# Retention's Gram matrix and values made before its heads, and a new order of loads ahead of the second expert layer's tiles

## The diff under test

In layer 1, scores are x_h (Wh Wh^T) k_h^T, so one Gram matrix Wh Wh^T per head replaces the projections of Q and K: the scores use the raw transposed context. The Gram matrices of all heads are made at the start of the cross attention from a second copy of the weight, turned on the host. The values are made with the context tile as the stationary operand, so that they need no transposes: those of heads 2 and 3 inside the cross attention (copied out, stored to HBM and loaded again in the heads), those of heads 0 and 1 between the batches of the layer norm of layer 1, whose loads of the context now stand ahead of the third batch's rows. The heads' loops are unrolled. The layer norm takes the first sum in the buffers of the later gate weight. In the expert tiles, the entry lists of tiles 0 to 7 are issued ahead of the down weights and those of 8 to 15 right behind them, the down products of the tiles 0 to 5 wait for as many experts' down weights as the tile's expert needs, and the clearing of the row buffers is gone.

```diff
@@ cross_attention: sync
+                sp.dma_start(pg.wh[:], pg.dram["wh"][:, 0:HV, :]).then_inc(wh_in, 16)
+                sp.dma_start(wh[:], pg.dram["wh"][:, HV:NH, :]).then_inc(wh_in, 16)
+                sp.dma_start(whT[:], pg.dram["whT"]).then_inc(wh_in, 16)
+                for i in range(NH - HV):
+                    sp.dma_start(cT[i][:], pg.dram["contextT"][HV + i]).then_inc(cT_in[i], 16)
                 for layer in range(2):
                     sp.dma_start(pg.dram[f"list{layer}"], pg.dram[f"unused{layer}"]).then_inc(listed, 16)
                 sp.wait_ge(zeroed, 1)
-                for e in range(2):
-                    for n in range(NT):
-                        sp.dma_start(pg.dram[f"total0_{e}"][n * P:(n + 1) * P, :], zeros[:]).then_inc(listed, 16)
+                def clear(tiles):
+                    for e in range(2):
+                        for n in tiles:
+                            sp.dma_start(pg.dram[f"total0_{e}"][n * P:(n + 1) * P, :], zeros[:]).then_inc(listed, 16)
+                clear(range(TB))
+                for g in range(VALUES):
+                    sp.wait_ge(value_copied, g + 1)
+                    sp.dma_start(pg.dram["vals"][g // TB, :, g % TB, :], v_out[:, g % 2, :]).then_inc(value_stored[g % 2], 16)
+                clear(range(TB, NT))
@@ cross_attention: scalar
+                def copy_values(g):
+                    act.wait_ge(valued, g + 1)
+                    if g < 2:
+                        act.wait_ge(masked, NT)
+                    else:
+                        act.wait_ge(value_stored[g % 2], 16 * (g // 2))
+                    nc.scalar.copy(v_out[:, g % 2, :], bank[4 + g % TB][:]).then_inc(value_copied, 1)
+                act.wait_ge(gram_ready, 1)
+                nc.scalar.copy(pg.gram[:], bank[4][:]).then_inc(gram_copied, 1)
                 act.wait_ge(scale_ready, 1)
                 for b in range(B):
                     four = slice(TB * b, TB * b + TB)
                     multiply_scale(2 * b, c[:, four, :].rearrange("p n d -> p (n d)"), scale[:, 1:2])
+                    if b:
+                        for g in range(2 * b - 2, 2 * b if b < B - 1 else VALUES):
+                            copy_values(g)
                     multiply_scale(2 * b + 1, xh[:, four, :].rearrange("p n d -> p (n d)"), scale[:, 0:1])
@@ cross_attention: tensor
+                def values(i):
+                    pe.wait_ge(cT_in[i], 16)
+                    for t in range(TB):
+                        g = i * TB + t
+                        if g >= TB:
+                            pe.wait_ge(value_copied, g - TB + 1)
+                        for b in range(B):
+                            last = nc.tensor.matmul(bank[4 + t][:, b * HD:(b + 1) * HD],
+                                                    cT[i][:, b * S + t * P:b * S + (t + 1) * P], wh[:, i, :],
+                                                    start=True, stop=True)
+                        last.then_inc(valued, 1)
+                pe.wait_ge(wh_in, 48)
+                for h in range(NH):
+                    last = nc.tensor.matmul(bank[4][:, h * HD:(h + 1) * HD], whT[:, h, :], whT[:, h, :], start=True,
+                                            stop=True)
+                last.then_inc(gram_ready, 1)
+                pe.wait_ge(gram_copied, 1)
+                values(0)
                 for n in range(NT):
                     if n % TB == 0 and n:
                         multiply(n - 1)
+                        if n == (B - 2) * TB:
+                            values(1)
                     turn(n)
@@ layernorm: scalar, behind normalise(b) and copies(b); woven = 3, 3, 2 and 0 value groups
+                    for g in woven[b]:
+                        act.wait_ge(valued, g + 1)
+                        nc.scalar.copy(heads.vals[g // TB][:, g % TB, :], bank[4 + g % TB][:]).then_inc(heads.value_ready, 1)
@@ layernorm: tensor, behind the last transposes of batch n // TB
+                    for g in woven[n // TB] if n % TB == TB - 1 else ():
+                        h, t = g // TB, g % TB
+                        if t == 0:
+                            pe.wait_ge(heads.cT_in[h], 16)
+                        if g >= TB:
+                            pe.wait_ge(heads.value_ready, g - TB + 1)
+                        for b in range(B):
+                            last = nc.tensor.matmul(bank[4 + t][:, b * HD:(b + 1) * HD],
+                                                    heads.cT[h][:, b * S + t * P:b * S + (t + 1) * P], pg.wh[:, h, :],
+                                                    start=True, stop=True)
+                        last.then_inc(valued, 1)
@@ layernorm: sync
                     if b >= 2:
                         sp.wait_ge(summed, TB * (b - 1))
-                    for e, to in enumerate((y[:, b % 2], spare[:, TB * b:TB * b + TB, :])):
+                    if b == 2:
+                        for h in range(HV):
+                            heads.load_context(sp, h)
+                    for e, to in enumerate((first[b % 2], spare[:, TB * b:TB * b + TB, :])):
                         sp.dma_start(to, routed[e][b * S:(b + 1) * S, :].rearrange("(n p) d -> p n d", p=P)
                                      ).then_inc(fetched[b][e], 16)
-                preload(sp)
+                for h in range(HV):
+                    heads.load_decay(sp, h)
@@ route1: vector
+                    nc.vector.tensor_scalar(pg.tile_down[:], te[:], 1.0, None, ALU.add)
@@ expert_tiles1: sync
-                for j in range(4):
-                    load_entries(j)
-                for e in range(E1):
-                    sp.dma_start(down_t[:, e, :], dram["down1"][e].rearrange("p c n -> p (c n)")).then_inc(down_in, 16)
-                for j in range(4, n_tiles):
+                for j in range(2 * LISTS):
+                    if j == LISTS:
+                        for i in range(E1):
+                            sp.dma_start(down_t[:, i, :], dram["down1"][i].rearrange("p c n -> p (c n)")
+                                         ).then_inc(down_in[i], 16)
+                    load_entries(j)
+                for i in range(E1):
+                    sp.wait_ge(down_in[i], 16)
+                    sp.sem_inc(down_landed, 1)
+                for j in range(2 * LISTS, n_tiles):
                     load_entries(j)
@@ expert_tiles1: gpsimd
-                for i in range(ROWS):
-                    nc.gpsimd.memset(rows[i], 0.0).then_inc(cleared, 1)
-                pool.wait_ge(cleared, ROWS)
@@ expert_tiles1: tensor, go_down (WATCHED = 6)
-                    if j == 0:
-                        pe.wait_ge(down_in, 16 * E1)
+                    if j <= WATCHED:
+                        n_loads = E1 if j == WATCHED else pe.value_load(pg.tile_down[0:1, j:j + 1], min_val=1, max_val=E1)
+                        pe.wait_ge(down_landed, n_loads)
+                        pe.sem_inc(found, 1)
@@ retention_heads: sync
             for h in range(2, NH):
-                sp.wait_ge(projected, (h - 1) * 12)
-                sp.wait_ge(weighed, (h - 1) * TB)
-                heads.load(sp, h, h % 2)
+                sp.wait_ge(mixed, (h - 1) * TB)
+                heads.load_context(sp, h)
+                heads.load_decay(sp, h)
+                heads.load_values(sp, h)
@@ retention_heads: tensor
-                pe.wait_ge(head_in[i], (h - i) * 24 + 48)
-                for r in range(12):
-                    pe.wait_ge(drained, h * 12 + r + 1)
-                    b = r % 4
-                    if r < 4:
-                        last = nc.tensor.matmul(bank[b][:], wh[i][:], cT[i][:, b * S:(b + 1) * S],
-                                                start=True, stop=True)
-                    elif r < 8:
-                        last = nc.tensor.matmul(bank[b][:], wh[i][:], xnT[:, h, b * S:(b + 1) * S],
-                                                start=True, stop=True)
-                    else:
-                        for bb in range(B):
-                            t0 = bb * S + b * P
-                            last = nc.tensor.transpose(bank[b][:, bb * HD:(bb + 1) * HD], kT[:, t0:t0 + P], pg.ident)
-                    last.then_inc(projected, 1)
-                pe.wait_ge(drained, h * 12 + 12 + 4)
+                for b in range(B):
+                    pe.wait_ge(drained, h * B + b + 1)
+                    nc.tensor.matmul(bank[b][:], pg.gram[:, h * HD:(h + 1) * HD], xnT[:, h, b * S:(b + 1) * S],
+                                     start=True, stop=True).then_inc(projected, 1)
+                pe.wait_ge(cT_in[i], 16 * (h // 2 + 1))
+                pe.wait_ge(drained, h * B + B + 4)
                 for t in range(TB):
                     pe.wait_ge(o_ready, h * TB + t + 1)
                     for b in range(B):
-                        last = nc.tensor.matmul(bank[4 + t][:, t * P:S], kT[:, b * S + t * P:b * S + t * P + P],
```

(77 more changed lines are left out.)

22 lines of the change are left out of this document (15 added, 7 removed).

## The program it belongs to

```python
# layer 0 cross "attention": batched product of fp8-rounded tensors
out = jnp.einsum('bmk,bkn->bmn', fp8(layernorm(x)), fp8(ctx))        # B=4, M=K=N=512
# ... layer 0: 64 experts, 6 of them per token, and a shared expert ...

# layer 1 retention: x = layernorm(x), k = v = ctx_2048, 4 heads of 128 columns
Q = jnp.einsum('bshd,hde->bshe', xh, Wh)
K = jnp.einsum('bshd,hde->bshe', kh, Wh)
V = jnp.einsum('bshd,hde->bshe', vh, Wh)
scores = jnp.einsum('bshe,bthe->bhst', Q, K) / jnp.sqrt(hd)
A = jnp.maximum(jnp.abs((scores * Dn).sum(axis=0)), 1.0)             # sum over the batch
O = jnp.einsum('hst,bthe->bshe', A, V).reshape(b, s, dim)
Y = (O - mu) / jnp.sqrt(var + GN_EPS) * gn_gamma + gn_beta
x = x + (relu(x @ wg_w) * Y) @ wo_w

# layer 1 experts: 16 experts, 4 per token, and a shared expert
gu = x @ gate_up_proj[e].T                                            # 512 -> 2 * 192
y = silu(g) * u @ down_proj[e].T                                      # 192 -> 512
```

## The kernel as it stood

| what | value |
|---|---|
| median of 3 timed runs | 1627.63 us |
| the profiled execution's own time / its span | 1632.2 / 1630.4 us |
| TensorE busy | 1337.3 us (82%) |
| VectorE / ScalarE / GpSimd busy | 512.3 / 404.3 / 648.7 us |
| mean granted TensorE clock | 0.934 |
| bytes moved by DMA | 273.29 MB |

### Profiler output for the unedited kernel

One profiled execution on the slowest core, in us unless ns is written; L12 is line 12 of the kernel. 1 busy time (PEld: TensorE's weight loads), 2 busy tenths in 40 slices (PEclk: granted clock), 3 DMA queues, 4 the chain that ended last, 5 costly groups with the idle time before them and its releaser, 6 DMA issues. The chain is left out here.

```text
span 1630.4 us, 18946 instructions
## 1 busy us (share of the span) xinstructions
PE 1337.3 (82%) x5733; PEld 809.9 (50%) x5735; DVE 512.3 (31%) x1356; ACT 404.3 (25%) x688; POOL 648.7 (40%) x611
## 2 busy tenths in 40 slices
PE   0147999599999999992499989788766999999997
PEld 0026676254554554540355477666533555555553
DVE  7875763011111111111711176547600111111111
ACT  3632321011111111110543311133102333333332
POOL 4230577333333333322440053216713555555553
PEclk9968999799999999996599999889978999999999
DMA  9106410199999999983521000274155655555644
GB/s 377 74 1 246 168 66 1 38 332 374 366 375 366 369 383 360 380 297 116 222 92 54 13 0 1 94 317 78 34 159 116 99 101 107 98 98 93 106 77 58
DMA packets 91021, 273.29 MB, mean 168 GB/s; under 512 B 26780, under 2 KB 29596, under 8 KB 77360
## 3 DMA queue, kind: packets, MB, share of 16 engines
q1 hardware_dynamic: 60448, 217.90, 36.1%
q0 software_dynamic: 30496, 54.43, 17.9%
HBM read 223.91 MB, written 52.64 MB: 170 GB/s over the span
## 5 line engine op out<-in xcount | busy, mean ns | idle before, releaser
L1680 PE MATMUL bank<-e_gate_up,x_res 128*128 x632 | 218.6, 489 | 2.8 <-ACT x_res L1726 2.8
L1643 POOL DMA_INDIRECT out<-x_res,e_entries x79 | 124.3, 1573 | 165.6 <-ACT x_res L1738 88.4
L1456 PE MATMUL bank<-e_gate_up,e_xT 128*64 128x352 f32 x1024 | 159.8, 464 | 0.7 <-ACT e_xT L1498 0.7
L499 PE MATMUL bank<-r_xnT,s_gate_up 128*128 128x256 f32 (+2 forms) x640 | 153.6, 400 | 8.2 <-DVE x_res L531 7.3
L1700 PE MATMUL bank<-e_down,x_res 96*128 x316 | 150.3, 598 | 1.8 <-DVE x_res L1762 1.8
L1411 POOL DMA_INDIRECT total<-e_y,e_targets x64 | 91.8, 1435 | 148.9 <-ACT e_y L1507 139.1
L1680 PEld LDWEIGHTS bank<-e_gate_up,x_res 128*128 128x128 f32 x632 | 114.4, 191 | 67.4 <-issue 5.2
L499 PEld LDWEIGHTS bank<-r_xnT,s_gate_up 128*128 128x128 f32 (+2 forms) x640 | 116.2, 184 | 41.5 <-issue 12.0
L624 POOL DMA_INDIRECT list<-r_entries,r_slots x96 | 94.6, 986 | 88.1 <-DVE r_entries L847 60.1
L508 PE MATMUL bank<-s_down,s_hT 128*128 128x512 f32 (+2 forms) x256 | 120.9, 613 | 10.2 <-DVE s_hT L526 10.2
L1456 PEld LDWEIGHTS bank<-e_gate_up,e_xT 128*64 128x64 f32 x1024 | 81.9, 138 | 80.9 <-issue 48.8
(11 more groups left out here) (274 smaller groups left out, 1880.3 us busy)
## 6 DMA issues: line engine op xcount, KB each, us to landing
e_gate_up<-in_gate_up SPq DMA_DIRECT2D x64, 1408.0 KB, 9.8
e_down<-in_down SPq DMA_DIRECT2D x32, 1024.0 KB, 12.8
e_down_rest<-in_down_rest SPq DMA_DIRECT2D x32, 384.0 KB, 16.3
e_gate_up<-in_gate_up SPq DMA_DIRECT2D x16, 768.0 KB, 16.3
total<-xa_zeros SPq DMA_DIRECT2D x32, 256.0 KB, 8.8
rows<-r_normed SPq DMA_DIRECT2D x32, 256.0 KB, 3.9
e_down<-in_down SPq DMA_DIRECT2D x16, 384.0 KB, 14.3
x_res<-in_x SPq DMA_DIRECT2D x4, 1024.0 KB, 8.8
```

What stands on the lines that cost most here:

```text
L499: last = nc.tensor.matmul(bank[5 + c % 2][0:w, half * UNIT:(half + 1) * UNIT], self.gate_up[:, k, half * self.width + o:half * self.width ...
L1456: last = nc.tensor.matmul(bank[half][r, 0:W], xT[:, k, r], gate_up[:, i, e, k, half * W:(half + 1) * W], start=(k == 0), stop=(k == KC - 1))
L1643: nc.gpsimd.indirect_dma_start(out=total, out_offset=bass.IndirectOffsetOnAxis(ap=entries[:, j, 0:1], axis=0), in_=y[j % 2], in_offset=Non ...
L1680: last = nc.tensor.matmul(bank[j % 2][:, 0:2 * W], xT[j % 2][:, k, :], gate_up[:, bass.ds(e * (KC * 2 * W) + k * 2 * W, 2 * W)], start=(k ...
```

## A guess before measuring

The prediction took TensorE to bound the heads and VectorE to pace the cross attention and layer norm. Its terms summed as 1627.6 - 24 - 14 + 6 = 1596 us, with a range of 1584 to 1611 us.

## On the chip

Run time went down by 1.0%.

The changed kernel takes 1614.28 us (median of 5 runs, 1607.78 to 1617.08), the kernel before in the same comparison 1628.94 us (5 runs, 1627.33 to 1635.75): a ratio of 0.9895, 95% interval 0.9863 to 0.9927. It is faster by 14.7 us of medians, where 32 us were forecast, and the time lies 3 us above the forecast's range. The two profiled spans differ by 18.1 us (1630.4 and 1612.3), more than the medians, as the profiled execution of the kernel before took 1632.2 us, 3.3 us above its median.

The account below looks back on a forecast made before the run.

Parts of the forecast that it names:

- 24 us off in the retention's heads: Heads: TensorE is the limit, so dropping the K projection (16.6 us) and value transposes (7.6 us) saves the whole 24 us.
- 14 off at the start of layer 1's expert tiles: Start of expert tiles: eight entry lists ahead of the weights shorten TensorE's row waits; some gathers come late; 14 us saved.
- 3 added in the cross attention: Cross attention: ScalarE must wait for stores between its scalings in the last batch, adding 3 us.
- 3 in the layer norm: Layer norm: 2 MB of context ahead of the third batch's rows, 6 us of transfer partly hidden, adds 3 us.
- the way by which the forecast could have failed: Early stages: moved work in series at low clock, 42 us against 38 saved, kernel at 1632 us; chance of slower 0.02.
- a wait of 13.7 us for gathered rows: Start of expert tiles: TensorE's longest wait for gathered rows, 13.7 us, goes with eight lists ahead of the weights.
- a shorter first wait: Start of expert tiles: TensorE's first row wait, 10.6 us, should shrink as first gathers stop sharing DMA engines with weights.
- the late gathers that the prediction warned of: Expert tiles: gathers and adds of tiles 4 to 8 run while weights land, some late; no separate size given.

## Afterwards

### Why the forecast of the gain was twice too large

The forecast was 1596 us: 24 us off in the retention's heads, 14 off at the start of layer 1's expert tiles, 3 added in the cross attention and 3 in the layer norm. Measured were 1614.3 against 1628.9 us. The direction was right and the range, which ended at 1611, was not.

**The main cause of the gain is the heads, and this term was right.** The heads were said to be bound by TensorE, so that the dropped projection of K (16.6 us) and the dropped transposes (7.6 us) would come off in full. From the last copy of the layer norm to the last copy of the heads' output the kernel before took 122.5 us and the changed one 98.2, that is 24.3 less. The two profiled executions differ by 18.1 us in all, so that the other stages together lost 6.2. The busy time of TensorE over these two stretches fell by 22.9 us (columns: length, then busy time of TensorE, its weight loads, VectorE, ScalarE and GpSimd, granted clock, DMA share, GB/s), first before, then after:
```profile
811.60:934.10 122.50, 117.05 (x360) 61.35 (x360) 14.15 (x32) 43.46 (x81) 23.81 (x17) 0.98 0.15 53
```
```profile
820.90:919.10 98.20, 94.12 (x264) 47.24 (x264) 14.64 (x32) 26.16 (x48) 23.79 (x17) 1.00 0.23 86
```
With the new tiles alone in the old kernel, its heads untouched, the time was 1631.4 against 1630.1 us (ratio 1.0012, 0.9992 to 1.0031): no gain without the heads. No run has the heads' part alone, so that its size rests on the two traces.

TensorE's work did not become less by this, it moved. Over the whole span it was busy for 1337.8 us, before for 1337.3: the 22.9 us that left the heads came back as 22.5 us of values and Gram matrices in the cross attention (first and third line) and in the layer norm (second line):
```profile
L397 PE MATMUL bank<-xa_wh,xa_cT 128*128 128x128 f32 x64 | 9.9, 326 | 6.3 <-ACT gram L274 6.3
L520 PE MATMUL bank<-wh,rt_cT 128*128 128x128 f32 x64 | 10.5, 338 | 0.0
L404 PE MATMUL bank<-xa_whT 128*128 128x128 f32 x8 | 2.1, 441 | 30.1 <-DMA xa_whT<-in_whT 30.1
```
The gain is that TensorE was idle there. This is also the answer to the way by which the forecast could have failed, that both early stages take 16.6 us of products each in series: the products took 9.9 and 10.5 us, and the two stages grew by 0 and 4.0 us.

**The tiles' start was the step that failed: 14 us forecast, 5.3 measured** (first gate product to last down product 413.4 us before, 408.1 after). The prediction took off a wait of 13.7 us for gathered rows and counted on a shorter first wait besides, and it put the wait of the first down product for its weights at nothing. The 13.7 us are gone, as forecast: with eight entry lists ahead of the down weights no gather waits behind them any more. The Trainium skill, page "DMA: Bandwidth & Descriptors", section "Queues, rings and completion order", says that each engine of the sixteen takes the descriptors of one ring in order; the kernel before agrees, where an entry list of 1 KB behind the weights took 20.9 us to land. What was misread is this.
- A new wait took half of it back. In the diff the landing of the weights is passed on by SyncE, and SyncE first issues eight more entry lists behind 6 MB of weights; one such issue of 1 KB took 4.11 us. TensorE waited 6.60 us for the relay, and the first expert's weights had landed 13 us before it began to wait. With two landings passed on ahead of those lists and nothing else changed, the first down product came 17.8 us behind the first gate product instead of 24.6, and the kernel took 1605.4 instead of 1614.3 us (6.7 of this lie in the tiles, the rest in stages that the edit leaves as they are). The stretch from first gate to last down product was then 401.4 us, 12.0 less than before: most of the 14 us were there to be had, and the order of one engine's instructions held back 6.7 of them.
- The stall also cost clock. TensorE did nothing for 6.6 us, and the four passes of the first down product behind it took 3.78 us at a granted clock of 0.50, the level of 1.2 GHz; where TensorE had come straight from the gate product they took 1.88 us at 1.00, the level of 2.4 GHz. The kernel with the early relay does not keep this gain: from the first to the last down product it takes 383.6 us, the changed one 383.5. Ahead of its fifth down product it waits 0.87 us for rows, one of the late gathers that the prediction warned of.
- The other wait for rows, 10.6 us, was said to shrink, as it was taken to come from the first gathers sharing the DMA engines with the weights. It is 10.4 us in the changed kernel. TensorE's own line shows why in the kernel before, with the first gather ahead of it:
```profile
1200.81 1.06 POOL L1629 DMA_INDIRECT x_res<-rows,e_entries  x1 [1.64 <-DMA e_entries<-list]
...
1204.54 1.12 PE L1668 MATMUL bank<-const,x_res 128*128 128x128 f32 x4 [10.56 <-DMA x_res<-rows,e_entries]
```
The first gather was issued at 1200.8 us, so the rows took under 4 us and the rest of that idle time lies before any gather: it is the end of the routing, its last addition to x at 1194.0 us and the issue of the first entry list at 1198.2, which the change leaves as it is (in the changed kernel, too, 6.8 of the 10.4 us lie ahead of the first gather).

**The cross attention cost nothing, where 3 us were forecast, but its tail did.** The forecast had ScalarE wait for the stores of the values. Those waits came to 0.3 us. Both kernels make the last addition to x at 124.2 us, with eight groups of value products and nine copies more in the changed one (123.8 to 124.2 us in three traces without these, 123.1 to 124.8 in five with them). ScalarE did wait 12.2 us for value products, but VectorE, which sets the pace there, waited less for products than before, 5.7 us instead of 9.4. What the forecast left out is the order on SyncE: 24 of the 32 zero fills (6 MB) now stand behind the last value store and are issued from 107.9 to 123.7 us, and the routing of layer 0 behind them takes 3.0 us longer: 2.7 us of it are there by the second of its four batches. With the fills put back ahead of the stores these 2.7 us were gone, and the routing took 204.3 us instead of 208.5. That alone made the kernel no faster (1616.3 us), as the tiles of layer 0 stream 135 MB of weights with the DMA engines busy all the time, and their length differs by up to 10 us between eight traces with the same instructions there. How much of the 3 us would come through to the end is open.

**The layer norm cost 4.0 us where 3 were forecast, but by another way.** The forecast had the third batch wait for its rows behind 2 MB of context. VectorE never waited for them. It waited 5.5 us in four for square roots (1.1 before), 3.11 us of it for one, since ScalarE first copies three groups of values that TensorE makes in 4.1 us at a mean granted clock of 0.68. With the copies moved behind the next batch's normalising, that wait was 0.27 us, and yet the layer norm took 71.5 us, no less than the 71.5 to 72.8 of the kernels without this edit (68.8 before): four of VectorE's small operations now fell together with GpSimd's sum of the third batch, 0.88 to 1.19 us each instead of 0.16, 3.8 us in all. The changed kernel itself has two of them there (0.73 and 1.19 us). In the kernel before that sum ran from 781.65 to 787.82 us, and these small operations came behind it, from 788.3 to 789.5. The 2 MB of context put the sum 4.9 us later against VectorE's first one. So the late rows do cost, through a collision and not through a wait; no run loads the context elsewhere, so that this share is read from the traces and not from an edit.
The Trainium skill, page "SBUF — State Buffer", section "Who interferes with whom", says that an operation of VectorE with two inputs in SBUF contends with one of GpSimd that reads SBUF, and that this contention is an exclusive lock. The trace agrees for the three of the four that have two inputs, two of them nearly as long as one of GpSimd's sums (1.18 and 1.23 us). The fourth has one input tensor and took 1.19 us all the same, while the reciprocal ahead of them, also with one, stayed at 0.18 us beside the sum.

**Unforeseen and in part open.** The routing of layer 1 to the first gate product took 161.2 to 161.9 us in every kernel with the changed tiles, 159.5 in the kernel before and 160.2 in the kernel before with three unused buffers. The change has one small operation of VectorE there, of 0.25 us, but 2.1 us arise in one place ahead of it. VectorE may normalise the second batch only when the rows of the first are stored, and these stores stand on SyncE's queue behind 12 MB of gate weights. First before, then after:
```profile
1084.74 0.55 DVE L1120 TENSOR_SCALAR r_normed<-x_res,r_mv,r_rs 128x512 f32<-128x512 f32 x1 [3.06 <-DMA rows<-r_normed]
```
```profile
1071.54 1.76 DVE L1203 TENSOR_SCALAR r_normed<-x_res,r_mv,r_rs 128x512 f32<-128x512 f32 x3 [6.15 <-DMA rows<-r_normed]
```
The last of these weights landed 30.8 us behind the first transpose of the stage before, 32.9 after, 33.4 with the new tiles alone and 31.8 with three unused buffers alone, though their loads begin at the same place in all of them. Why the same 12 MB take longer to land is open. The later end of layer 0 in the changed kernel's trace (5.3 us) is 3.0 us of the late zero fills and 2.3 us within the spread of the weight streams; two unused SBUF buffers and the 2 MB in HBM, added to the old kernel, did not reproduce it in one trace.

The account by the two traces, in us: 24.3 off in the heads, 5.3 in the tiles and 0.3 in the output product, 4.0 added in the layer norm, 3.0 and 2.3 in layer 0 and 2.4 in the second routing, sum 18.2 of the 18.1 us between the two spans. The forecast's 32 less the 8.7 us missed in the tiles, 5.3 in layer 0, 2.4 in the second routing and 1.0 in the layer norm, plus 3.0 not spent in the cross attention and 0.3 each more in the heads and the output product, is the same 18.2.

### What to carry to other kernels

When a wait is relayed by another engine, read what that engine does before it reaches the relay: a landing that is passed on behind eight queued issues is as late as the last of them. When work is moved into a stage whose engines look idle, check the engine that executes in order around it (ScalarE ahead of a square root, SyncE ahead of a fill) and not the busy share alone. Before an idle time is credited to a suspected cause, see when the work that ends it was issued: here 6.8 of the 10.6 us lay before it.

### What the runs showed of the hardware

- An issue on SyncE is not always short: the 1 KB entry list took 0.33 us as a rule and up to 4.11 us while 6 MB stood ahead in its queue (4.72 us in the kernel with the early relay).
- Additions, products and one scalar operation of VectorE on 128 x 4 elements took up to 1.19 us instead of 0.16 while GpSimd's sums of 128 x 512 elements ran beside them; a reciprocal of the same size stayed at 0.18.
- The tiles of layer 0, with the same instructions, took 408.2 to 418.1 us in eight traces, on at least two chips, and TensorE's idle time ahead of the down products makes up the difference (23.2 to 33.0 us); a kernel that differs from the one before in unused buffers alone ran from 1626.7 to 1642.0 us in ten runs, at a ratio of 1.0031 (1.0007 to 1.0054). Why was not found.
